# Routing factors of the experts sent through DRAM and broadcast by DMA, in place of a TensorE spread

## What was changed

- The routing factors stay whole in float32. After their transpose (now issued at n = 6 of the quad before) ScalarE copies the 16 rows out of PSUM and sends them to a DRAM tensor. For every block two DMAs on SyncE's queue read one expert's row of 512 factors each and write it to 64 partitions of an SBUF ring of eight blocks. GpSimd multiplies the block's product with that ring slot. The TensorE pass `spread`, the selection matrix, the split of the factors into two parts and VectorE's second multiplication are gone.
- Down follows its gate and up by four blocks.
- Remainders: even blocks on GpSimd, odd blocks and the shared one on VectorE; the remainder of the normalised input goes to VectorE from quad 1 on. The layer norm's application goes from VectorE to ScalarE, two quads ahead.
- The last attention body: the expert weights are split and quad 0's layer norm, logits and routing are made within steps 1 to 3, and the order of the work around them is changed.

```diff
-    LAG = 3
+    LAG = 4
...
-        sel_f = craw_flat.rearrange("p (n r) -> p n r", n=8)
-        sel = pt_lo[:]
-        route_t = pt_hi[:, 0:4, :].rearrange("p n t -> p (n t)")
...
+        ring = keys_flat[:, 0:4096].rearrange("p (n t) -> p n t", n=8)
...
+        x2_f = ctr[:].rearrange("p a t -> p (a t)")
+        xn2_first = keys_flat[:, 3328:3328 + QT].rearrange("p (n d) -> p n d", n=4)
+        xn2 = probs[:, 0].rearrange("p h k -> p (h k)")[:, 0:QT].rearrange("p (n d) -> p n d", n=4)
+        route_t = probs[:, 1].rearrange("p h k -> p (h k)")[0:EXPERTS, 0:QT]
+        x2_bank, route_bank, y_bank = bank[6], bank[5], bank[4]
...
+            def route_ready(quad):
+                sp.wait_ge(route_stored, 16 * (quad + 1))
+            def load_spread(quad, n):
+                for a in range(2):
+                    sp.dma_start(ring[a * MID:(a + 1) * MID, n, :],
+                                 routes[bass.ds(quad, 1), 2 * n + a, :].to_broadcast([MID, QT])
+                                 ).then_inc(spread_in[n], 16)
+            def store_out(quad):
                 sp.wait_ge(out_made, quad + 1)
                 sp.dma_start(out[:, bass.ds(4 * quad, 4), :], out_sb).then_inc(out_stored, 16)
+            def quad_body(quad, first):
+                route_ready(quad + 1)
+                for n in range(8):
+                    if n == 7 and not first:
+                        store_out(quad - 1)
+                    sp.wait_ge(scaled, 8 * quad + n + 1)
+                    load_spread(quad + 1, n)
+            sp.wait_ge(ffn_lo_made, 4)
+            route_ready(0)
+            for n in range(8):
+                load_spread(0, n)
+            quad_body(0, True)
+            with sp.Fori(1, QUADS - 1) as quad:
+                quad_body(quad, False)
+            store_out(QUADS - 2)
+            store_out(QUADS - 1)
...
+                    if last and s == 1:
+                        split_ctx(group + 1, 1 - parity, i + parity)
                     if not (last and s == 3):
                         halves = (0,) if late else (0, 1)
                         shift(pair + 1, (s + 1) % 2, halves)
+                        if last and s == 1:
+                            weight_low(0)
+                        if last and s == 2:
+                            weight_low(2)
                         normalise(pair + 1, (s + 1) % 2, halves)
+                        if last and s == 1:
+                            weight_low(1)
                     if r == 0 and not last:
                         split_ctx_t(group + 2, parity, i + 1)
                     if s == 2 and not last:
                         deviations(i + 1)
-                    if r == 1 and not first:
+                    if last and s == 3:
+                        pool.wait_ge(scores_done, 2 * PAIRS)
+                        nc.gpsimd.memset(route_fill, 0.0).then_inc(route_filled, 1)
+                    if r == 1 and not first and not last:
                         deviation2(group - 2)
-                    if r == 1 and not (last and parity == 1):
+                    if r == 1 and not last:
                         split_ctx(group + 1, 1 - parity, i + parity)
-                    if last and s == 1:
...
+                    if last and s == 3:
+                        weight_low(3)
+            def weight_low(k):
+                hi, lo, raw = ffn_parts[k]
+                pool.wait_ge(ffn_hi_made, k + 1)
+                nc.gpsimd.tensor_tensor(lo, raw, hi, ALU.subtract).then_inc(ffn_lo_made, 1)
...
+            def scale(quad, n):
+                pool.wait_ge(spread_in[n], 32 * (quad + 1))
+                pool.wait_ge(prod_made, BLOCKS * quad + n + 1)
+                at = hid(n)
+                nc.gpsimd.tensor_tensor(at, at, ring[:, n, :], ALU.mult).then_inc(scaled, 1)
             def hid_low(quad, n):
-                rows = P if n < BLOCKS - 1 else MID
-                step_no = BLOCKS * quad + n
-                pool.wait_ge(hid_hi_made, step_no + 1)
+                pool.wait_ge(hid_hi_made, BLOCKS * quad + n + 1)
                 at = place(n)
-                nc.gpsimd.tensor_tensor(hid_lo[0:rows, at], hid[0:rows, at], hid_hi[0:rows, at],
...
+                nc.gpsimd.tensor_tensor(hid_lo[:, at], hid(n), hid_hi[:, at],
+                                        ALU.subtract).then_inc(even_lo_made, 1)
+            def quad_body(quad, first):
+                for n in range(BLOCKS - 1):
+                    scale(quad, n)
+                    if n % 2 == 1:
+                        hid_low(quad, n - 1)
+                    if n in (3, 4, 5, 6) and first:
+                        deviation2(GROUPS - 7 + n)
...
+                    if last and s == 3:
+                        pe.wait_ge(attn_copied, group - 1)
+                        add_heads(1 - parity, range(8 * r, 8 * r + 8))
...
+                    if last and s == 2:
+                        logits(0, key_bank[0])
                     if last and s == 3:
                         pe.wait_ge(masked, 2 * PAIRS)
-                        turn_x2(0, score_bank[1])
+                        turn_x2(1, x2_bank, xn2)
+                        turn_attn(GROUPS - 2, acc[:, GT:2 * GT])
                     if r == 0 and not first:
                         pe.wait_ge(masked, 2 * pair + 3)
                         turn_attn(group - 2, score_bank[0])
...
                         pe.wait_ge(keys_copied, 8 * new + j0 + 1)
                         project_keys(into, j0 + 3, key_bank[3])
-                    if not (first and parity == 0):
+                    if not (first and parity == 0) and not (last and s == 3):
                         if r == 0:
                             if first:
                                 pe.wait_ge(b_lo_made, 4)
...
                             at_least(pe, attn_copied, group - 1)
                         add_heads(1 - parity, range(8 * r, 8 * r + 8))
-                    if last and s == 3:
-                        pe.wait_ge(x2_made, GROUPS - 2)
-                        logits(0, score_bank[0])
+                    if last and s == 1:
+                        pe.wait_ge(keys_copied, 8 * GROUPS)
+                        turn_x2(0, key_bank[0], xn2_first)
...
+            def gate_up(quad, n, ahead=True):
                 hi = x2_hi[:, bass.ds(quad, 1), :].rearrange("p a t -> p (a t)")
                 lo = x2_lo[:, bass.ds(quad, 1), :].rearrange("p a t -> p (a t)")
-                q = n % 2
...
                 if n == BLOCKS - 1:
-                    at_least(pe, hid_made, 8 * quad + n - 1)
-                    three(spread_bank[q][:], wg_hi[:, n, :], wg_lo[:, n, :], hi, lo).then_inc(gate_done, 1)
+                    if ahead:
+                        pe.wait_ge(route_copied, quad + 2)
+                    three(route_bank[:], wg_hi[:, n, :], wg_lo[:, n, :], hi, lo).then_inc(gate_done, 1)
                     return
+                q, bank_free = n % 2, BLOCKS * quad + (n - 1 if n >= 2 else n - 2)
+                if n == 0:
+                    pe.wait_ge(x2_lo_made, quad + 1)
+                at_least(pe, silu_made, bank_free if n != 1 else BLOCKS * quad - 1)
                 three(gate_bank[q][:], wg_hi[:, n, :], wg_lo[:, n, :], hi, lo).then_inc(gate_done, 1)
-                at_least(pe, hid_made, 8 * quad + n - 1)
...
+                at_least(pe, prod_made, bank_free if n != 1 else BLOCKS * quad - 1)
+                three(up_bank[q][:], wu_hi[:, n, :], wu_lo[:, n, :], hi, lo).then_inc(up_done, 1)
...
+            def quad_body(quad, first, ahead):
                 for n in range(BLOCKS):
-                    if n == 0:
-                        pe.wait_ge(x2_lo_made, quad + 1)
+                    gate_up(quad, n, ahead > 0)
+                    if first and n == 0:
+                        pe.wait_ge(r_lo_made, 4 * PAIRS)
+                        pe.wait_ge(attn_copied, GROUPS - 1)
+                        pe.wait_ge(x2_made, GROUPS - 1)
+                        add_heads(1, range(HEADS // 2))
+                        turn_route(0, route_bank)
+                        add_heads(1, range(HEADS // 2, HEADS))
+                    if n == 0 and ahead >= 1:
+                        pe.wait_ge(x2_lo_made, quad + 2)
+                        logits(quad + 1, x2_bank)
                     if first and n == 1:
-                        spread(quad, n)
...
+                        pe.wait_ge(x2_made, GROUPS - 1)
+                        turn_attn(GROUPS - 1, acc[:, GT:2 * GT])
                     if n >= LAG:
                         down(quad, n - LAG)
                     elif not first:
                         down(quad - 1, BLOCKS - LAG + n)
-                    if n == 0:
...
+                    if n == 6 and ahead >= 1:
+                        turn_route(quad + 1, route_bank)
+                    if n == LAG + 2 and not first:
+                        turn_y(quad - 1)
+                    if n == 7 and ahead == 2:
```

(190 more changed lines are left out.)

217 lines of the change are left out of this document (62 added, 155 removed).

## The computation

```python
x = x + attention(layernorm(x), ctx)                   # 16 heads of 64, causal
h = layernorm(x).reshape(-1, 128)                      # 4096 tokens
shared = silu(h @ ws_gate) * (h @ ws_up) @ ws_down
scores = sigmoid(h @ gate_w.T)                         # 16 experts
topk_w, topk_idx = top_k(scores, 2)
topk_w = topk_w / (topk_w.sum(-1) + 1e-20) * 2.5
route = zeros(T, 16).at[arange(T)[:, None], topk_idx].set(topk_w)
g, u = einsum('th,ehm->etm', h, w_gate), einsum('th,ehm->etm', h, w_up)
eo = einsum('etm,emh->eth', silu(g) * u, w_down)       # m = 64
x = x + einsum('te,eth->th', route, eo) + shared
```

## Baseline

| what | us |
|---|---|
| median of 3 runs | 565.33 (565.31 to 566.7) |
| the profiled execution's own time | 563.87 |
| its span in the trace | 562.0 |
| TensorE busy (PE) | 529.4, 94% |
| VectorE busy (DVE) | 454.1, 81% |
| ScalarE busy (ACT) | 327.0, 58% |
| GpSimd busy (POOL) | 319.0, 57% |

### One profiled run, no edit

How to read it: one execution, slowest core, us unless ns; L and a number is a source line. 1 busy time by engine, 2 the same in 40 slices (tenths; PEclk the granted TensorE clock), 3 DMA queues, 4 the chain that set the end, 5 groups by cost and what they waited for, 6 DMA issues and landing times.

```text
span 562.0 us, 11119 instructions
## 1 busy us (share of the span) xinstructions
PE 529.4 (94%) x3388; PEld 420.3 (75%) x3388; DVE 454.1 (81%) x1062; ACT 327.0 (58%) x599; POOL 319.0 (57%) x314
## 2 busy tenths in 40 slices
PE   7989999999999999999999984898999999999996
PEld 4767787887887887877878854786878777787774
DVE  5699887887888878878878888669797797977865
ACT  2657666666656756756666654534645546455463
POOL 2646657647647656656666644635645556455551
PEclk9999999999999999999999998799999999999999
DMA  8041011011001101101100300000000000000001
GB/s 256 18 149 38 2 38 39 6 33 37 17 20 37 32 5 37 37 0 37 37 0 28 119 1 1 1 1 1 0 20 0 19 19 0 19 0 19 19 0 39
DMA packets 10502, 16.62 MB, mean 30 GB/s; under 512 B 1714, under 2 KB 5874, under 8 KB 10354
## 3 DMA queue, kind: packets, MB, share of 16 engines
q1 hardware_dynamic: 9840, 15.05, 8.5%
q10 hardware_dynamic: 642, 1.32, 0.7%
HBM read 14.27 MB, written 2.10 MB: 29 GB/s over the span
## 4 chain that ended last, share of the span: by engine, by line
PE 70%; DVE 17%; issue 6%; ACT 3%; POOL 2%; DVEq 1%; DMA 1%; ACTq 0%; POOLq 0%
PE bank L438 14%; PE bank L440 14%; PE bank L439 14%; PE bank L479 9%; PE bank L499 8%; PE bank L488 5%; DVE keys L1216 4%; PE bank L691 2%; DVE picked L1193 1%; DVE r_lo L938 1%; PE bank L529 1%; PE bank L537 1%; DVE craw L1228 1%; DVE marked L1188 1%; PE bank L459 1%
## 5 line engine op out<-in xcount | busy, mean ns | idle before, releaser
L412 POOL TENSOR_TENSOR r_lo<-keys,r_hi 128x512 fp32r<-128x512 f32 (+1 forms) x69 | 89.4, 1300 | 85.4 <-ACT r_hi L767 85.4
L938 DVE TENSOR_TENSOR r_lo<-bank,r_hi 128x512 fp32r<-128x512 f32 x128 | 79.4, 682 | 35.3 <-ACT r_hi L767 35.3
L767 ACT ACTIVATE r_hi<-bank 128x512 fp32r<-128x512 f32 (+1 forms) x136 | 70.8, 602 | 63.0 <-PE bank L499 53.3
L342 POOL TENSOR_TENSOR probs<-probs,inv 128x512 f32<-128x512 f32 x62 | 64.5, 1061 | 74.8 <-DVE inv L1035 74.8
L334 POOL TENSOR_TENSOR probs<-probs,row_max 128x512 f32<-128x512 f32 x62 | 64.8, 1045 | 49.2 <-DVE row_max L1019 49.2
L438 PE MATMUL bank<-ct_hi,m_hi 128*128 128x256 f32 x256 | 76.3, 298 | 0.7 <-POOL ct_lo L315 0.7
L767 ACT ACTIVATE keys<-bank 128x512 f32<-128x512 f32 x128 | 72.7, 591 | 6.8 <-PE bank L440 4.8
L438 PE MATMUL bank<-r_hi,b_hi 128*128 128x256 f32 x256 | 73.8, 288 | 0.0
L439 PE MATMUL bank<-r_hi,b_lo 128*128 128x256 f32 x256 | 73.3, 286 | 0.0
L440 PE MATMUL bank<-r_lo,b_hi 128*128 128x256 f32 x256 | 73.1, 286 | 0.0
L440 PE MATMUL bank<-ct_lo,m_hi 128*128 128x256 f32 x256 | 72.5, 283 | 0.0
(11 more groups left out here) (139 smaller groups left out, 1284.7 us busy)
## 6 DMA issues: line engine op xcount, KB each, us to landing
craw<-in_ctx SPq DMA_DIRECT2D x32, 128.0 KB, 2.8
ctr<-in_ctx_t SPq DMA_DIRECT2D x16, 128.0 KB, 2.3
xt<-in_x_t SPq DMA_DIRECT2D x16, 128.0 KB, 2.4
out_x<-craw SPq DMA_DIRECT2D x8, 256.0 KB, 2.0
xall<-in_x SPq DMA_DIRECT2D x1, 1536.0 KB, 7.1
keys<-in_w_gate SPq DMA_DIRECT2D x1, 576.0 KB, 3.4
keys<-in_wk ACTq DMA_DIRECT2D x2, 256.0 KB, 4.7
keys<-in_wq SPq DMA_DIRECT2D x2, 256.0 KB, 4.1
```

The lines of the kernel that those rows point to most:

```text
L342: nc.gpsimd.tensor_tensor(part, part, inv[:, 8 * half:8 * half + 8].unsqueeze(2).to_broadcast([P, 8, SEQ]), ALU.mult).then_inc(probs_made, 1)
L412: nc.gpsimd.tensor_tensor(hid_lo[0:rows, at], hid[0:rows, at], hid_hi[0:rows, at], ALU.subtract).then_inc(hid_lo_made, 1)
L767: copy = lambda dst, src: nc.scalar.activation(dst, src, ACT.Copy)
L938: sub = lambda dst, a, b: nc.vector.tensor_tensor(dst, a, b, ALU.subtract)
```

## Timing with the edit

New time over old: 1.0265, so slower.

The changed kernel takes 580.14 us (median of 4 runs, 580.02 to 580.5) where the kernel before takes 565.32: a ratio of 1.0265, 95% interval 1.0245 to 1.0285. It is 14.8 us slower, where about 29 us less had been forecast.

What follows compares the result with a forecast made beforehand. TensorE was taken to bound the experts; from 565.3 us, 22.5 for the quads, 6 for the seam and 1 for the tail came off, giving 536 us, 8 times in 10 between 527 and 549.

Steps and rivals of the forecast that it cites:

- What takes the work over has room: GpSimd's twelve operations per quad would take about 14 to 16 of 20.5 us, VectorE's work about 17, down from 19.20.
- the quad of 20.5 us: Experts: a quad falls from 23.48 to about 20.5 us, 3.0 saved in each of seven quads.
- The prediction's way to the other side: GpSimd and broadcast transfer in series hold a block to 2.7 us, quad over 24, kernel near 570; chance of slower 0.06.
- The clock: Experts before the change: TensorE busy 22.36 of a quad's 23.48 us at full clock, a pass slot being 0.23 us.
- The seam: From 330 to 375 us, PE busy 32.75 of 45 us at mean clock 0.89; credited 6 us, with a large doubt.
- the route transpose: In each quad, its wait for VectorE's last split, nearly all of 1.12 us idle, vanishes when issued at n = 6.
- Eight passes: The spread multiplication's passes in each quad, 0.23 us each; without them a quad loses 1.84 us.
- The first quad: The experts' first quad, which now also awaits the trip through DRAM, saves some 1.9 us.
- The tail: The kernel's end, with four downs to fill its waits, gives about 1 us.

## Afterwards

### Why the prediction was wrong

**The main cause.** At each of six quad boundaries TensorE stops for 2.9 to 3.3 us (17.8 us in all) ahead of the next quad's logits, until VectorE has made the remainder of the next quad's input, whose bank the logits overwrite, and then runs its passes at 1.2 GHz for up to 7 us. With only VectorE's and TensorE's order changed at that place the kernel took 550.6 us instead of 580.1; that is the number that shows it. With most of the stop filled by passes without use (2.6 of the 17.8 us were left) it took 566.1 us, so about 14 us of the loss is the clock and some 15 the time lost in the stops themselves.

**What makes the stop** is the longer chain together with in-order queues. A block's product now passes from VectorE to GpSimd (1.29 to 1.67 us), to ScalarE's copy, to a remainder. ScalarE, waiting for a product of block 6, holds up the silu of block 8 and the two copies of the input; VectorE, waiting for block 7's copy, holds up the input's remainder. With the multiplication cut from 512 columns to 8 and the order left alone the kernel took 548.1 us. The stops were halved by this and not undone (9.7 us in all, and a half-rate stretch after four of the six). The rest of what it saved lies outside the stop: with only VectorE's order changed the stops were as short, 10.3 us in all, and the kernel took 560.8 us. So the multiplication on GpSimd costs time by itself, some 12.7 us as estimated from these two kernels. Whether by its length in each block's chain or by slowing VectorE, which was busy 17.5 us of a quad beside the full multiplication and 14.0 beside the cut one, these runs don't separate.

**The step that failed** is "What takes the work over has room", with the quad of 20.5 us that was built on it. The room was there: per quad GpSimd is busy 16.9 us and VectorE about 17.7, a little above the 14 to 16 and 17 foreseen. But busy time was set against the quad, and the question was when one result, the input's remainder, would be ready. Its place in the order of the two engines was not looked at, nor that TensorE now needs it at n = 0 for the bank and no longer only a quad later for the product. The prediction's way to the other side had the series through GpSimd and foresaw a quad over 24 us, but put it on the pace of every block and on the transfer, and gave it 0.06. The transfer was not it: with the transfers cut to 8 columns the kernel still took 576.2 us, and past the first quad the multiplication waited for none.

**The clock** was left at full speed in the sum. The trace of before held a sign: in its seam, idle stretches go with a mean clock of 0.89, and this was counted as a gain to come, not as a price for a new stop. The Trainium skill, in "TensorE: Matmul & The Clock Gate", section "HAM oscillation — how this bites in real kernels", describes loops that wait once in each pass and start slow each time. The trace agrees: a stop of 2.9 us at each boundary, and passes 0.43 us apart behind it.

**What was right.** Moving the route transpose to n = 6 took its wait from 1.13 to under 0.2 us. The seam was credited with 6 us, and the first gate pass starts 6.1 us earlier (355.0 against 361.1); which of the moved pieces gave this wasn't tried. Eight passes are gone from a quad: with both orders mended it takes 22.5 us against 23.5.

**What was too large beyond the main cause.** Even mended, with both orders changed, the kernel stands at 550.6 and not at 536. In the mended kernel a quad is 2 us longer than the 20.5 forecast: 1.1 us of it is the wait of the first down pass for ScalarE to empty the accumulator (7.5 us in seven waits), and here too ScalarE's queue holds the result up. Its copy of the accumulator stands behind a copy that waited 1.70 us for GpSimd's multiplication (start, duration, engine, line; L442 is the multiplication):

```profile
396.64 0.63 ACT L775 ACTIVATE r_hi<-keys 128x512 fp32r<-128x512 f32 x1 [1.70 <-POOL keys L442]
397.17 0.58 ACT L775 ACTIVATE craw<-bank 128x512 f32<-128x512 f32 x1
...
397.89 0.49 PE L468 MATMUL bank<-r_hi,m_hi 128*128 128x512 f32 x1 [1.39 <-ACT craw L775]
```

With the multiplication cut to 8 columns the trace has no such wait. That in the kernel before the logits and a spread pass stood in between may have hidden it there; this is argued from the order and wasn't tried. Each short stop costs the distance of a refilled pipeline (0.34 us instead of 0.23) besides. The first quad was credited with 1.9 us and gained 0.3: from its first gate pass to the second quad's it takes 30.7 us (355.0 to 385.7) where it took 31.0 (361.1 to 392.1). It waits 1.5 and 2.2 us for VectorE's products, and its first multiplication began 3.6 us after its product was there, with the trip through DRAM. With the multiplication cut to 8 columns and the same transfers it took 27.8 us. The tail gained nothing either: from the last gate pass to the end it is 9.8 us (568.3 to 578.1), and was 9.5 (552.5 to 562.0).

### What to carry to other kernels

When work is moved to an engine with room, don't stop at its busy time: for each result that the bounding engine waits for, write down what stands in front of it in every in-order queue on its way, and when it is then ready. An instruction that frees a bank for the bounding engine goes ahead of those that only feed a later block. A stop that comes back in every round of a loop is priced with the clock: here stops of 3 us cost 29.5 / 6 = 4.9 us each, and filling it with passes without use showed which part was which.

### What the runs showed of the hardware

GpSimd and VectorE slow each other. In the changed kernel GpSimd's multiplication of 128x512 float32 (begun at 412.05) took 1.67 us where it met VectorE's remainder with both inputs in SBUF, and the next (begun at 414.31) 1.29 us beside an operation of VectorE that reads one input from PSUM (`bank`):

```profile
411.88 0.68 DVE L971 TENSOR_TENSOR r_lo<-keys,r_hi 128x512 fp32r<-128x512 f32 x1
412.05 1.67 POOL L442 TENSOR_TENSOR keys<-keys 128x512 f32<-128x512 f32 x1 [0.27 <-DVE keys L1242]
...
414.15 0.68 DVE L1251 TENSOR_TENSOR craw<-bank,xall 128x512 f32<-128x512 f32 x1
414.31 1.29 POOL L442 TENSOR_TENSOR keys<-keys 128x512 f32<-128x512 f32 x1 [0.59 <-DVE keys L1242]
```

In the other direction VectorE's multiplication of 64 elements per partition took 1.31 us beside GpSimd's full multiplication, and 0.22 us in the kernel with the 8-column one:

```profile
460.54 1.67 POOL L442 TENSOR_TENSOR keys<-keys 128x512 f32<-128x512 f32 x1 [1.15 <-DVE keys L1242]
460.98 1.31 DVE L1228 SCALAR_TENSOR_TENSOR xt<-picked,best_inv 128x64 f32<-128x64 f32 x1
```

```profile
420.68 0.22 DVE L1228 SCALAR_TENSOR_TENSOR xt<-picked,best_inv 128x64 f32<-128x64 f32 x1
```

The Trainium skill, in "GPSIMD Engine Reference", section "1. Specifications", says that GpSimd's SBUF interfaces are shared with VectorE, with contention when VectorE has two SBUF inputs; the two lengths agree.

The low clock (0.50, 1.2 GHz) came after each of the six stops of 2.9 to 3.3 us in the changed kernel, after one of them only some 2 us behind the restart. A stop of this length didn't bring it every time: with the transfers cut to 8 columns, one stop of 2.94 us was followed by full clock throughout its quad. With VectorE's order changed (a stop of 2.3 us, then five of 1.6) three of six were followed by a half-rate stretch, with the 8-column multiplication (one of 1.9, five of 1.6) four of six, and with the logits one block later (one of 1.3, five of 0.9) none. So the length of a stop doesn't decide alone; what else does, these runs don't show.
